# Expert rows that carry gate and token, in units of 256, and results scattered to their tokens

## The diff under test

A row of `slot_inputs` becomes 258 words wide and carries, beside the mean, the number of its row in a new tensor `token_results` and its gate. Each block of phase A therefore holds two copies of the mean (ScalarE makes the second). Phase B walks over units of 256 rows instead of pairs; its rows come through a ring of four, ScalarE copies them to one staging tile, the split has one buffer, VectorE multiplies the result by the gate, and GpSimd scatters it with two indirect DMAs a unit to the rows of the tokens. Phase C reads these rows contiguously on SyncE's queue, GpSimd adds the two of a token, and VectorE adds the sum to the features. Rows that hold no token have a row number out of bounds; `slot_results` and its clearing are gone.

```diff
-    PAIR = 2 * TOK
-    REGION = -(-N // PAIR) * PAIR
+    WIDE = H + 2
+    REGION = -(-N // TOK) * TOK
...
-    slot_x = nc.dram_tensor("slot_inputs", (XROWS, H), F32)
-    slot_y = nc.dram_tensor("slot_results", (YROWS, H), F32)
+    slot_x = nc.dram_tensor("slot_inputs", (XROWS, WIDE), F32)
+    results = nc.dram_tensor("token_results", (LAYERS * 2 * N + P, H), F32)
...
                         clear(slot_x, XR, 2 * b + k)
-                        clear(slot_y, YR, 2 * b + k)
...
+        def fetch_block(sp, y_got, l, b, v, rows):
+            hold(sp, combined, NB * l + b + 1)
+            at = results[0:LAYERS * 2 * N, :].rearrange("(l k n) f -> l k n f", l=LAYERS, k=2)[bass.ds(l, 1), :, bass.ds(b * P, rows), :]
+            sp.dma_start(y_got[0:rows, v], at.rearrange("o k p f -> p (o k) f")).then_inc(got[v], 16)
...
+            def both(b, v, i, rows):
+                hold(pool, got[v], got_count(l, v, i))
+                nc.gpsimd.tensor_tensor(y_got[0:rows, v, 0], y_got[0:rows, v, 0], y_got[0:rows, v, 1], ALU.add
+                                        ).then_inc(y_sum, 1)
...
-            hold(dve, got[v], 32 * ((GOTHER if v else GFIRST) * l + i + 1))
             hold(dve, hT_done, n + 1)
-            for k, part in enumerate((h_hi, h_lo)):
-                nc.vector.scalar_tensor_tensor(y_got[R, v, k], y_got[R, v, k], g_all[R, bass.ds(b, 1), k],
-                                               part[R, bass.ds(b, 1)].rearrange("p o f -> p (o f)"), ALU.mult, ALU.add)
+            hi, lo = (t[R, bass.ds(b, 1)].rearrange("p o f -> p (o f)") for t in (h_hi, h_lo))
+            nc.vector.tensor_tensor(h_new[R, v % 2], hi, lo, ALU.add)
+            if between is not None:
+                between()
             dve.drain()
-            nc.vector.tensor_tensor(h_new[R, v % 2], y_got[R, v, 0], y_got[R, v, 1], ALU.add).then_inc(new_ready, 1)
+            hold(dve, y_sum, NB * l + b + 1)
+            nc.vector.tensor_tensor(h_new[R, v % 2], h_new[R, v % 2], y_got[R, v, 0], ALU.add).then_inc(new_ready, 1)
...
+                    def twin(b):
+                        at = bass.ds(b % AGG, 1)
+                        hold(act, agg_ready, NB * l + b + 3)
+                        nc.scalar.activation(agg_out[:, at, 1, 0:H].rearrange("p o f -> p (o f)"),
+                                             agg_out[:, at, 0, 0:H].rearrange("p o f -> p (o f)"), ACT.Copy
+                                             ).then_inc(twin_ready, 1)
...
+                    with pool.Fori(0, pairs) as i:
                         for p in range(2):
+                            for s in range(2):
+                                hold(pool, y_final, 2 * (units + l + 2 * i + p) + s + 9)
+                                nc.gpsimd.indirect_dma_start(
+                                    out=results[:], out_offset=bass.IndirectOffsetOnAxis(ap=dest[:, p, s:s + 1], axis=0),
+                                    in_=y_sb[:, p, s], in_offset=None, bounds_check=LAYERS * 2 * N - 1, oob_is_err=False
+                                    ).then_inc(y_out[p], 16)
...
+                    def stage_rows(X, U):
+                        hold(act, x_in[0], 16 * (before[2] + U // 2 + 1) + 1)
+                        hold(act, x_in[1], 16 * (before[2] + (U + 1) // 2) + 1)
+                        hold(act, xT_done, 2 * X + 2)
+                        nc.scalar.activation(x_now[:], x_rows[:, bass.ds(U % RING, 1), :, 0:H].rearrange("p o s f -> p (o s) f"),
+                                             ACT.Copy).then_inc(x_staged, 1)
+
+                    def unit(e, G, S, U):
+                        X = G + l
                         if e < NWEAK:
                             for s in range(2):
-                                act.wait_ge(y_ready, 2 * G + s + 3)
-                                nc.scalar.activation(y_sb[:, p, s], y_sb[:, p, s], ACT.Relu).then_inc(y_relu, 1)
+                                hold(act, y_done, 2 * G + s + 1)
+                                upper(X + 1, s)
+                            stage_rows(X + 2, U + 2)
                             return
...
+                    def gated(e, U):
+                        nc.vector.tensor_copy(
+                            dest[:, bass.ds(U % 2, 1)].rearrange("p o s -> p (o s)"),
+                            x_rows[:, bass.ds(U % RING, 1), :, H:H + 1].rearrange("p o s f -> p (o s f)"))
+                        dve.drain()
+                        for s in range(2):
+                            y = y_sb[:, bass.ds(U % 2, 1), s].rearrange("p o f -> p (o f)")
+                            gate = x_rows[:, bass.ds(U % RING, 1), s, H + 1:H + 2].rearrange("p o f -> p (o f)")
+                            if e < NWEAK:
+                                last = nc.vector.tensor_scalar(y, y, 0.0, gate, ALU.max, ALU.mult)
+                            else:
+                                last = nc.vector.tensor_scalar(y, y, gate, None, ALU.mult)
+                            last.then_inc(y_final, 1)
+
+                    def sent(U):
+                        hold(dve, y_out[0], 32 * (before[3] + U // 2) + 16)
+                        hold(dve, y_out[1], 32 * (before[3] + (U + 1) // 2) + 16)
+
+                    def unit(e, G, S, U):
+                        X = G + l
...
+                            for s in range(2):
+                                lower(X + 1, s)
+                        sent(U)
+                        for s in range(2):
+                            result(e, G, U, s)
+                            if e < NWEAK:
+                                lower(X + 1, s)
+                        gated(e, U)
...
+                    def transposes(X, s):
+                        hold(pe, x_staged, X + l + 1)
                         for k in range(KH):
+                            last = nc.tensor.transpose(bank[x_bank[s]][:, k * P:(k + 1) * P],
+                                                       x_now[:, s, k * P:(k + 1) * P], identf[:])
+                        last.then_inc(xT_done, 1)
+
+                    def unit(e, G, S, U):
+                        X = G + l
+                        if e < NWEAK:
                             for s in range(2):
+                                hold(pe, xl_ready, 2 * X + s + 1)
+                                transposes(X + 1, s)
                                 hold(pe, y_ready, 2 * G + s + 1)
                                 terms = [(a, w, k) for k in range(KH)
-                                         for a, w in ((x_hi[:, p], w_hi), (x_hi[:, p], w_lo), (x_lo[:, p], w_hi))]
+                                         for a, w in ((x_hi, w_hi), (x_hi, w_lo), (x_lo, w_hi))]
```

More of the change, by code:

```diff
@@ L810, in join @@
             hold(eng, phase_end, 5 * n)
[L812 to L836, removed]
@@ L838, in combine, with blocks_in_turn, got_count @@
-        def combine(dve, y_got, l, b, v, i, rows=P):
+        def blocks_in_turn(eng, step):
+            with eng.Fori(0, (NB - 1) // GOT) as i:
+                for v in range(GOT):
+                    step(GOT * i + v, v, i, P)
+            step(NB - 1, 0, (NB - 1) // GOT, LROWS)
+        def got_count(l, v, i):
+            return 16 * ((GOTHER if v else GFIRST) * l + i + 1)
+        def fetch_block(sp, y_got, l, b, v, rows):
+            hold(sp, combined, NB * l + b + 1)
+            at = results[0:LAYERS * 2 * N, :].rearrange("(l k n) f -> l k n f", l=LAYERS, k=2)[bass.ds(l, 1), :, bass.ds(b * P, rows), :]
+            sp.dma_start(y_got[0:rows, v], at.rearrange("o k p f -> p (o k) f")).then_inc(got[v], 16)
@@ new lines, in fetch_results, with add_results, combine @@
+        def fetch_results(sp, y_got, l):
+            blocks_in_turn(sp, lambda b, v, i, rows: fetch_block(sp, y_got, l, b, v, rows))
+        def add_results(pool, y_got, l):
+            def both(b, v, i, rows):
+                hold(pool, got[v], got_count(l, v, i))
+                nc.gpsimd.tensor_tensor(y_got[0:rows, v, 0], y_got[0:rows, v, 0], y_got[0:rows, v, 1], ALU.add
+                                        ).then_inc(y_sum, 1)
+            blocks_in_turn(pool, both)
+        def combine(dve, y_got, l, b, v, rows=P, between=None):
@@ L902, in gnn_program @@
             slot_now = sb2("slot_now", [P, 2, 2], U32)
[L903 to L906, removed]
             taken_i = sb2("taken_i", [P, NE], I32)
-            sums = [sb2(f"sums{i}", [P, 2 * NE], F32) for i in range(2)]
-            pairs_before = sb2("pairs_before", [P, 3], F32)
+            sums = [sb2(f"sums{i}", [1, 2 * NE], F32) for i in range(2)]
+            before_f = sb2("before_f", [1, 4], F32)
+            grown = sb2("grown", [1, 4], F32)
+            halves = sb2("halves", [1, 2], I32)
+            delta = sb2("delta", [1, NE], F32)
+            unit_no = sb2("unit_no", [1, UNITS + 3], F32)
+            past = sb2("past", [1, UNITS + 3, NE], F32)
+            row_f = sb2("row_f", [1, UNITS + 3], F32)
+            unit_row = sb2("unit_row", [1, UNITS + 3], I32)
```

(130 more changed lines are left out.)

202 lines of the change are left out of this document (86 added, 116 removed).

## The computation

```python
h = x @ W_in + b_in
for l in range(L):                       # 3 layers, N = 3125, H = 256
    agg = segment_sum(h[src], dst, num_segments=N) / deg
    logits = concatenate([h, agg], axis=-1) @ router_W[l] + router_b[l]
    vals, idx = top_k(logits, 2)
    gates = softmax(vals, axis=-1)
    gate_dense = zeros_like(logits).at[rows, idx].set(gates)
    weak = relu(einsum('nh,ehf->nef', agg, weak_W[l]) + weak_b[l])          # 4 experts
    sh = relu(einsum('nh,ehf->nef', agg, strong_W1[l]) + strong_b1[l])      # 4 experts
    strong = einsum('nef,efh->neh', sh, strong_W2[l]) + strong_b2[l]
    moe = einsum('ne,neh->nh', gate_dense, concatenate([weak, strong], axis=1))
    h = h + sigmoid(h @ conf_W[l] + conf_b[l]) * moe
return h @ W_out + b_out
```

## Where the time went without the edit

| what | value |
|---|---|
| profiled execution, its own time | 1849.22 us |
| its span | 1847.7 us |
| TensorE busy | 1408.7 us (76%) |
| VectorE busy | 1136.3 us (61%) |
| GpSimd busy | 748.2 us (40%) |
| ScalarE busy | 734.0 us (40%) |
| setup, 0 to 541 us: VectorE busy, granted TensorE clock | 443.8 us, 0.85 |
| phase A of layer 1, 541 to 730 us: TensorE busy, clock | 169.7 us, 0.94 |
| phase B of layer 1, 730 to 885 us: TensorE busy, clock | 144.7 us, 0.97 |
| phase C of layer 1, 885 to 985 us: TensorE busy, GpSimd busy, clock | 50.9 us, 58.3 us, 0.54 |

### One profiled run, no edit

How to read it: one execution, slowest core, us unless ns; L and a number is a source line. 1 busy time by engine, 2 the same in 40 slices (tenths; PEclk the granted TensorE clock), 3 DMA queues, 4 the chain that set the end, 5 groups by cost and what they waited for, 6 DMA issues and landing times. The chain is left out here.

```text
span 1847.7 us, 39557 instructions
## 1 busy us (share of the span) xinstructions
PE 1408.7 (76%) x8243; PEld 1096.4 (59%) x8243; DVE 1136.3 (61%) x4196; ACT 734.0 (40%) x1627; POOL 748.2 (40%) x956
## 2 busy tenths in 40 slices
PE   4956666666659995899567999489567999489745
PEld 3822222222237774799555777479566777489733
DVE  5369999999936664555453666455453666455454
ACT  1212222222236662555334665255334665255401
POOL 2057887878832222211571222221472223221165
PEclk9997887888879997999657999799757999799955
DMA  2024554454445561523223664352333664352243
GB/s 60 3 89 131 175 175 135 158 175 157 172 165 173 202 205 61 183 86 102 91 82 127 204 202 148 110 178 86 108 89 126 203 201 151 112 168 86 67 121 89
DMA packets 156752, 247.25 MB, mean 134 GB/s; under 512 B 43441, under 2 KB 117645, under 8 KB 156649
## 3 DMA queue, kind: packets, MB, share of 16 engines
q1 hardware_dynamic: 72808, 131.55, 22.2%
q0 software_dynamic: 26240, 70.01, 11.4%
q10 hardware_dynamic: 57600, 44.54, 7.5%
HBM read 133.15 MB, written 112.85 MB: 133 GB/s over the span
## 5 line engine op out<-in xcount | busy, mean ns | idle before, releaser
L1466 PE MATMUL bank<-h_parts,shared 128*128 128x512 f32 x1875 | 485.5, 407 | 21.2 <-ACT shared L1151 21.2
L347 POOL TENSOR_SCALAR oh_s<-iota_s,key_s 128x128 f16<-128x128 f16 x490 | 334.4, 697 | 163.9 <-DVEq L500 91.9
L1466 PEld LDWEIGHTS bank<-h_parts,shared 128*128 128x128 f32 x1875 | 341.5, 191 | 85.3 <-issue 21.4
L611 PE MATMUL bank<-oh_m,oh_s 128*128 128x400 f16 x980 | 255.1, 412 | 139.5 <-POOL oh_s L347 101.2
L1104 POOL DMA_INDIRECT slot_inputs<-phase_buffer,slot_now x150 | 149.9, 999 | 388.1 <-DVEq L1326 317.4
L515 DVE TENSOR_SCALAR oh_m<-iota_m,key_m 128x400 f16<-128x400 f16 x980 | 298.5, 367 | 0.0
L611 PEld LDWEIGHTS bank<-oh_m,oh_s 128*128 128x128 f16 x980 | 97.0, 111 | 286.1 <-POOL oh_s L347 144.2
L1151 ACT ACTIVATE shared<-at_in_sb 128x640 fp32r<-128x640 f16 x375 | 242.7, 724 | 2.4 <-issue 1.6
L1122 POOL DMA_DIRECT2D slot_results<-phase_buffer x104 | 75.4, 725 | 404.3 <-DVE phase_buffer L1373 219.1
L388 ACT ACTIVATE piece<-bank 128x400 f16<-128x400 f32 x196 | 98.4, 503 | 327.5 <-PE bank L611 291.2
L148 PE MATMUL bank<-identf,h_new 128*128 128x128 f32 x200 | 67.3, 440 | 129.8 <-DVE h_new L848 122.4
(11 more groups left out here) (160 smaller groups left out, 2373.3 us busy)
## 6 DMA issues: line engine op xcount, KB each, us to landing
at_in_sb<-at_scratch SPq DMA_DIRECT2D x75, 800.0 KB, 4.7
slot_inputs<-zero ACTq DMA_DIRECT2D x24, 1280.0 KB, 5.6
stage<-slot_inputs SPq DMA_DIRECT2D x107, 256.0 KB, 2.7
slot_results<-phase_buffer POOLq DMA_DIRECT2D x104, 256.0 KB, 2.7
at_scratch<-piece SPq DMA_DIRECT2D x25, 800.0 KB, 6.1
stage<-in_pieces SPq DMA_DIRECT2D x60, 256.0 KB, 2.7
slot_results<-zero ACTq DMA_DIRECT2D x24, 512.0 KB, 6.3
slot_inputs<-phase_buffer,slot_now POOLq DMA_INDIRECT x150, 3.0
```

Source lines behind the costliest of these rows:

```text
L347: last = nc.gpsimd.tensor_scalar(oh_s[:, gi % 4, c], iota_s[:], key_s[:, par, s:s + 1], None, ALU.is_equal)
L611: last = nc.tensor.matmul(bank[gi % 4][:, 0:MW], oh_s[:, gi % 4, c], oh_m[:, gi % 2, c], start=(c == 0), stop=(c == CH - 1))
L1466: last = nc.tensor.matmul(bank[u][:, 0:2 * H], at_r[:, slot, s, :], h_parts[:, s].rearrange("p k f -> p (k f)"), start=(a + s == 0), stop= ...
```

## Timing with the edit

Run time went up by 1.4%.

The changed kernel takes 1877.52 us (median of 4 runs, 1872.98 to 1880.96) against 1850.8 us before: a ratio of 1.0144, with a 95% interval of 1.0111 to 1.0177. It is slower by about 27 us, 1.4%, which is clear of the spread of the runs. The profiled execution took 1880.96 us and has a span of 1879.3 us.

A forecast was written before the change was run, and what follows sets the result against it. It took strong tiles as bound by TensorE and combining as paced by two GpSimd gathers. Sum: 1849 - 55 (strong tiles) + 27 (weak units) + 8 (clock) - 70 (combining) + 5 (borders) = 1764 us, range 1710 to 1815.

The forecast's parts named there:

- Fewer tiles: Expert stage: some 19 of 104 tiles, padding, vanish, 9 strong and 10 weak; nine fewer strong tiles give -55 us.
- The weak unit: Expert stage: lost second buffers, copies and scatters make a unit 3.5 us; 48 units cost 168 us against 141, +27 us.
- The lower clock: Weak units of the expert stage: a part-time lower clock adds about 8 us.
- the strongest way to slower: Weak units at half clock take 6 us (+147), GpSimd's add keeps combining at its old rate: 1946 us; slower 0.09.
- Combining: Combining stage: contiguous read, GpSimd add and three VectorE passes cut a block from 3.2 to 2.2 us; 75 blocks, -70 us.
- Stage borders: Borders between stages: extra staging and waits cost +5 us.

## Review

### Why the prediction was wrong

The prediction was 1764 us, faster, in a range of 1710 to 1815 us; measured were 1877.52 us against 1850.8 us before. The direction was wrong. (A weak unit is 256 rows that meet one weight matrix of an expert, a strong one 256 rows that meet two; a tile is what a unit was before. The stages below are those of the two profiled executions, whose spans are 31.6 us apart.) **The main cause is the hand-over between weak units: ScalarE copies the next rows to the only staging tile after the unit's last matmul, TensorE idles 2.06 us a unit for it (layer 2: 39.2 us over 19 units), and its clock falls to 0.66.** Weak units took 252.2 us in place of 153.8, +98.4 us, where all that became faster gave 51.4 + 43.9 = 95.3 us, and longer borders, aggregation and setup took back another 28.6 us. With nothing changed but that copy, made in two halves, each right behind the copy of the same half's upper part, the kernel took 1818.58 us, faster than before.

- **Fewer tiles.** The prediction said that about 19 of 104 tiles are padding that units of 256 rows drop, nine strong and ten weak. There were 17 fewer, eight strong and nine weak. Eight strong units gave -51.4 us, where nine were to give -55; a strong unit took 6.13 us, a strong tile before 6.18, and the clock stayed near full (0.97 to 1.00, before 1.00). This step held.
- **The weak unit: the step that failed.** The prediction named the right suspects (one staging tile and one split buffer, two copies of about 1.2 us between two units, two scatters), put a unit at 3.5 us and gave 8 us to a lower clock: +35 us in all. It measured 5.15 us a unit, +98.4 us. The 2.43 us that the prediction took for a weak tile before is one tile of the trace; the mean of the weak stretches is 153.8 / 58 = 2.65. Nine tiles fewer save 9 x 2.65 = 24 us, and 49 units of 2.50 us more cost 122 us. Of these 122, about 47 are the clock: with ten matmuls a unit added in the idle time, the clock was 0.98 and the weak stretches took 205.3 us. The remaining 75 are in the main the hand-over: 2.06 us of waiting a unit where a tile had waited 0.48. In one unit of layer 2, followed step by step, it is 1.96 us: 1.01 for the two copies, 0.53 on ScalarE between them, and 0.42 from TensorE's end to the first copy and from the last copy to the transposes. The prediction names 1.2 us for the copies and nothing for the rest.
- **Which suspect mattered.** The 3.5 us mixed the copies with the scatters. A third scatter a unit left the weak stretches at 253.1 us in the changed kernel, so the results had slack. Only with the early copy, at 3.90 us a unit, did a third scatter cost 0.70 us a unit, a lower clock included: the results are a second limit, close behind the first. The early copy took 61 of the 122 us back. Why the unit did not return to 2.65 us is known in part: with the early copy TensorE still waited 44 us in the three weak stretches for the staging copy and 33 us for VectorE's split, and VectorE 17 us for scatters; how these share the other 61 us is open.
- **The lower clock.** The prediction saw it as the strongest way to slower: weak units half idle on TensorE, at half clock as the combining stage is (0.50 in layer 1 of the kernel before), 6 us each, and no gain in combining, 1946 us in all. It gave slower a chance of 0.09. In its sum the clock stood at 8 us, without a working; it measured 47 us. The weak tiles before ran at 0.95 with half a microsecond of waiting each, so they gave no measure for 2 us of waiting in a turn of 5. The Trainium skill says on the page "TensorE: Matmul & The Clock Gate", section "What's actually happening": "the default state is throttled, and activity releases the throttle." The trace agrees: 0.66 became 0.98 when matmuls were added and nothing was taken away. One run shows that the share of waiting does not settle it: with the early copy TensorE waited 40% of the layer 2 stretch, as in the changed kernel, at a clock of 0.94.
- **Combining.** The prediction had 3.2 us a block fall to 2.2, -70 us. That combining would gain by the contiguous read was right: VectorE waited 21.0 us for gathered rows in layer 1's combining before, and no longer does. The size was off: blocks took 2.41 to 2.52 us, -43.9 us. GpSimd's addition, which replaced the gathers, slows VectorE's passes beside it from 0.42 to as much as 0.95 us; with the addition left out, layer 1's blocks took 2.16 us in place of 2.49, at the same clock of 0.50. The Trainium skill's page "SBUF — State Buffer", section "Who interferes with whom", says that a VectorE instruction with two SBUF inputs contends with a GpSimd instruction that reads SBUF. The trace agrees: VectorE's split pass has two such inputs, and its median went from 707 to 425 ns when GpSimd no longer added.
- **Stage borders.** Foreseen were +5 us. The way from aggregation to the first unit grew by 10.9 us and that from the last unit to the first add by 10.1 us. In aggregation the 6.4 us more of layer 1 (174.2 against 167.8 us from first to last matmul) stay unexplained; the other two layers did not grow.

### What to carry to other kernels

When a change takes a second buffer away, draw the chain that must now finish between the last use of the one buffer and its next use, add the time between the copies, and from engine to engine, to the copies themselves, and compare it with the period of the loop: a loop of 2.65 us has no room for 2 us. A wait on TensorE is paid twice where it lets the clock fall; 0.96 us of each unit here was the clock, so price a stretch with a new wait at both clock levels. The place of a copy can matter more than its cost: the same bytes copied in two halves and earlier took 59 us off.

### What the runs showed of the hardware

- Adding work made the kernel faster: 490 matmuls of 128x256 in TensorE's idle time took 49 us off, by raising the granted clock of the weak stretches from 0.66 to 0.98.
- The early copy left TensorE waiting 29.6 us of a 73.6 us stretch (40%), the same share as the changed kernel's 39.2 of 97.5 us, and yet the clock was 0.94 and not 0.66. The share of waiting time alone did not tell the clock here; why is left open.
- The two indirect scatters of a unit, of 128 rows each, followed each other on GpSimd after 1.28 us (0.98 of issue and 0.30 between), and landed 2.8 us after their issue (median of 180).
- GpSimd's add of 128x256 in float32 took 0.72 us at best and up to 1.00 us beside VectorE, whose pass of 0.42 us took up to 0.95 us at the same time.
